# Mixing with the values as weights, the result turned back, and the order of the period around it

## What was changed

- The mixing takes V (keys x 64) as weights and streams 256 queries of the turned probabilities. Heads of even number write partitions 0 to 63 of a bank, those of odd number 64 to 127, in turn. ScalarE copies the two banks to SBUF and TensorE turns them back with four transposes. V loses its 65th column.
- The sum of the softmax comes from the exponentials' `accum_out`; masked keys, whose K is zero, are taken out by their number times exp(-max).
- VectorE evicts the queries in periods whose attended unit is in layer 1 or 2; ScalarE does in the others.
- The mixing stands ahead of the alignment's sums and the feed-forward in the period; the turning for the norm stands behind the turning of the probabilities; the feed-forward writes two banks (7 and 6), half by half. The high parts of a coming batch are made in the middle of the period.
- TensorE's loop jumps between `early` and `late` of a round's first period.

```diff
 def period(it, l, c):
+    def early():
+        step("align_sent", closed)
+        step("scores_0", attend)
+        if few_keys:                  # attended unit in layer 0
+            spread, maxes_0, exps_0, scores_1, maxes_1, values_0, values_out, exps_1, center
+        else:
+            values_0, maxes_0, spread, scores_1, exps_0, values_1, maxes_1, center, exps_1
+        natural, align_taken, queries
+    def late():
+        natural_out
+        queries_out_act if few_keys else values_out, [align_split,] queries_out_dve
+        [centered,] align_low, turn_0, turn_1, turn_2, turn_3, keep, weights, align_rest
+        norm, norm_out, norm_parts, keys, row, keys_out, row_out, [align_split,]
+        mix, mix_out, [normed,] align_turn, align_turn_out, align_out_0, back_0, blend_0
+        [back_1, blend_1,] align_out_1, [align_add,] align_parts, encode_first, align_turned
+        feed_0, [back_1, blend_1,] row_taken, feed_1, feed_out, leak, encode
+        align_scores, align_probs, [align_add]
```

```diff
 def mix(u):                                            # TensorE
-    for s in range(ST):
-        for j in range(HEADS):
-            h = HEAD_OF_SLOT[j]
...
-            for b, (t, n) in enumerate(blocks):
-                mm = pe.matmul(ps[:, BANK_MIX + s, h * VH:(h + 1) * VH], prob_t[0:n, j, b, s * P:(s + 1) * P],
-                               v[u.c][0:n, b, h, :], start=b == 0, stop=b == len(blocks) - 1)
-        mm.then_inc(av_mm, 1)
+    for m in range(DT):
+        for b, (t, n) in enumerate(blocks):
+            for j in (m, m + 2):
+                h = HEAD_OF_SLOT[j]
...
+                rows = slice(DH * (h % 2), DH * (h % 2) + DH)
+                mm = pe.matmul(ps[rows, BANK_MIX + m, 0:S], v[u.c][0:n, b, h, :], prob_t[0:n, j, b, :],
+                               start=b == 0, stop=b == len(blocks) - 1)
+        mm.then_inc(av_mm, 1)
+
+def back(u, m):
+    pe.wait_ge(att_rd, u.n * DT + (m + 1))
+    for s in range(ST):
+        mm = pe.transpose(ps[:, BANK_MIX + m, s * P:(s + 1) * P], att_t[:, m, s * P:(s + 1) * P], ident[:])
+    mm.then_inc(back_mm, 1)

 def exps(u, s):                                        # ScalarE
     act.activation(prob[:, s, j, 0:n], bank2(2 * s + j // 2)[:, j % 2, 0:n], ACT.Exp,
-                   bias=nmax[:, s, j:j + 1]).then_inc(p_rd, 1)
+                   bias=nmax[:, s, j:j + 1], accum_out=p_sum[:, s, j:j + 1]).then_inc(p_rd, 1)
+    if s == ST - 1:
+        act.activation(none_exp[:], nmax[:], ACT.Exp).then_inc(nexp_rd, 1)
+
+def mix_out(u):
+    for m in range(DT):
+        act.wait_ge(av_mm, u.n * DT + (m + 1))
+        act.wait_ge(back_mm, u.n * DT)
+        act.activation(att_t[:, m, :], ps[:, BANK_MIX + m, 0:S], ACT.Copy).then_inc(att_rd, 1)

+def queries_out(u):                                    # VectorE
+    dve.wait_ge(q_mm, u.n + 1)
+    for m in range(DT):
+        ins = dve.tensor_scalar(qt[u.c][:, m, :], bank2(BANK_Q)[:, m, :], cols[:, COL_BQ, u.l, m:m + 1], 0.0, ALU.add, ALU.max)
+    ins.then_inc(q_rd, 1)
+
+def weights(u):
...
+    dve.scalar_tensor_tensor(p_kept[:], none_exp[:], masked[:], p_sum[:], ALU.mult, ALU.add).then_inc(kept_rd, 1)
...
+    dve.reciprocal(rsum[:], p_kept[:]).then_inc(rsum_rd, 1)
...
+    dve.tensor_tensor(rscale[:], rsum[:], keep_q[u.c][:].unsqueeze(2).broadcast_to([P, ST, HEADS]), ALU.mult
+                      ).then_inc(rscale_rd, 1)
```

More of the change, by code:

```diff
@@ L129, in build_program @@
         none_keep = sb("none_keep", [P, 1])
+        some_keep = sb("some_keep", [P, 1])
+        masked = sb("masked", [P, 1])
         keep_v = sb("keep_v", [P, ST])
@@ L136, in build_program @@
         prob_t = sb("prob_t", [P, HEADS, ST, S])
+        p_sum = sb("p_sum", [P, ST, HEADS])
+        none_exp = sb("none_exp", [P, ST, HEADS])
+        p_kept = sb("p_kept", [P, ST, HEADS])
+        rsum = sb("rsum", [P, ST, HEADS])
         rscale = sb("rscale", [P, ST, HEADS])
+        att_t = sb("att_t", [P, DT, S])
         res = sb("res", [P, ST, D])
@@ L307, in period @@
                     closing = None
+                few_keys = attend is not None and attend.l == 0
                 def step(name, u):
@@ L311, in step @@
                         do(name, u)
[L313 to L316, removed]
-                    step("natural", project)
[L319 to L326, removed]
-                    step("natural_out", project)
[L328 to L377, removed]
+                def early():
+                    step("align_sent", closed)
+                    step("scores_0", attend)
+                    if few_keys:
+                        step("spread", feed)
+                        step("maxes_0", attend)
+                        step("exps_0", attend)
+                        step("scores_1", attend)
+                        step("maxes_1", attend)
+                        step("values_0", attend)
+                        step("values_out", attend)
+                        step("exps_1", attend)
+                        step("center", feed)
+                    else:
+                        step("values_0", attend)
+                        step("maxes_0", attend)
+                        step("spread", feed)
+                        step("scores_1", attend)
+                        step("exps_0", attend)
+                        step("values_1", attend)
+                        step("maxes_1", attend)
+                        step("center", feed)
+                        step("exps_1", attend)
+                    step("natural", project)
+                    step("align_taken", opened_at(k - 1))
+                    step("queries", project)
@@ new lines, in late @@
+                def late():
+                    step("natural_out", project)
+                    if few_keys:
+                        step("queries_out_act", project)
+                    else:
+                        step("values_out", attend)
+                        if closing is None:
+                            step("align_split", opening)
+                        step("queries_out_dve", project)
+                    if closing is not None:
+                        step("centered", feed)
+                    step("align_low", closing)
+                    step("turn_0", attend)
+                    step("turn_1", attend)
+                    step("turn_2", attend)
+                    step("turn_3", attend)
+                    step("keep", project)
+                    step("weights", attend)
+                    step("align_rest", closing)
+                    step("norm", feed)
+                    step("norm_out", feed)
+                    step("norm_parts", feed)
+                    step("keys", project)
+                    step("row", project)
+                    step("keys_out", project)
+                    step("row_out", project)
+                    if few_keys or closing is not None:
+                        step("align_split", opening)
+                    step("mix", attend)
+                    step("mix_out", attend)
+                    if closing is not None:
+                        step("normed", feed)
+                    step("align_turn", closing)
+                    step("align_turn_out", closing)
+                    step("align_out_0", closing)
+                    step("back_0", attend)
+                    step("blend_0", attend)
+                    if closing is not None:
+                        step("back_1", attend)
+                        step("blend_1", attend)
+                    step("align_out_1", closing)
+                    if k < 3:
+                        step("align_add", closing)
+                    step("align_parts", opening)
+                    step("encode_first", coming)
+                    step("align_turned", closing)
+                    step("feed_0", feed)
+                    if closing is None:
+                        step("back_1", attend)
+                        step("blend_1", attend)
+                    if feed is not None:
+                        step("row_taken", project)
+                    step("feed_1", feed)
+                    step("feed_out", feed)
+                    step("leak", feed)
+                    step("encode", feed)
@@ L379, in period @@
                     step("align_scores", opening)
                     step("align_probs", opening)
[L381 to L391, removed]
@@ L392, in period, with whole, after_first @@
-                step("encode_first", coming)
-                step("align_parts", opening)
-            def rounds(it):
+                    if k >= 3:
+                        step("align_add", closing)
+                return early, late
+            def whole(it, l, c):
+                for part in period(it, l, c):
+                    part()
+            def after_first(it):
                 for l in range(LAYERS):
                     for c in range(CHAINS):
-                        period(it, l, c)
+                        if (l, c) != (0, 0):
```

(130 more changed lines are left out.)

58 lines of the change are left out of this document (24 added, 34 removed).

## What the kernel has to compute

```python
# 64 batches; x (64, 256, 256), ctx (64, 77, 256); H = 4 heads of 64
def _L0_xattn_ref(target, hidden, trans_W, trans_b):         # the alignment
    attn = softmax(einsum('bsd,btd->bst', hidden, target))
    ti = einsum('bst,btd->bsd', attn, target)
    return tanh(concatenate([hidden, ti], -1) @ trans_W + trans_b) + hidden

def _mha_layer(q, k, v, ...):                                # layer 0: k = v = ctx; layers 1, 2: k = v = q
    Q, K, V = relu(q @ Wq + bq), relu(k @ Wk + bk), relu(v @ Wv + bv)
    scores = einsum('hbqd,hbkd->hbqk', Qh, Kh) / sqrt(dh)
    key_mask = sign(abs(sum(k, -1)))
    scores = where(key_mask == 0.0, NEG, scores)
    attn = softmax(scores) * sign(abs(sum(q, -1)))           # query mask
    out = einsum('hbqk,hbkd->hbqd', attn, Vh)                # the mixing
    return _layer_norm(out + q)                              # ddof = 1
for i in range(3):
    enc = _mha_layer(q, k, v, ...)
    enc = leaky_relu(enc @ Wff[i] + bff[i], 0.2) + enc
    q = k = v = enc
```

## The kernel as it stood

| what | before |
|---|---|
| time, median of 3 runs | 2906.7 us (2903.12 to 2907.01) |
| the profiled execution: its own time / its span | 2900.23 us / 2898.4 us |
| TensorE (PE) busy | 2827.7 us, 98% |
| VectorE (DVE) busy | 2189.0 us, 76% |
| ScalarE (ACT) busy | 1915.6 us, 66% |
| GpSimd (POOL) busy | 1093.0 us, 38% |
| chain that ended last, by engine | PE 82%, DVE 13%, issue 2%, ACT 1% |
| chain, longest lines | L671 17%, L489 13%, L490 11%, L491 11%, L655 9%, L636 9%, L681 4% |
| granted TensorE clock, mean | 0.998 |

### One profiled run, no edit

One profiled execution on the slowest core, in us unless ns is written; L12 is line 12 of the kernel. 1 busy time (PEld: TensorE's weight loads), 2 busy tenths in 40 slices (PEclk: granted clock), 3 DMA queues, 4 the chain that ended last, 5 costly groups with the idle time before them and its releaser, 6 DMA issues.

```text
span 2898.4 us, 72391 instructions
## 1 busy us (share of the span) xinstructions
PE 2827.7 (98%) x23552; PEld 2626.3 (91%) x23552; DVE 2189.0 (76%) x8031; ACT 1915.6 (66%) x5889; POOL 1093.0 (38%) x1540
## 2 busy tenths in 40 slices
PE   7999999999999999999999999999999999999998
PEld 6999999999999999999999999999999999998987
DVE  6777777777777777777777777777777777777776
ACT  4666666666666666666666666666666666666665
POOL 3343434343333334343434334343434343434332
PEclk9999999999999999999999999999999999999999
DMA  3000000000000000000000001010000000000000
GB/s 97 2 30 2 30 5 26 15 17 23 9 24 7 30 1 30 6 26 10 22 15 17 24 7 30 1 30 5 26 5 26 15 17 24 7 18 13 12 2 16
DMA packets 62459, 52.34 MB, mean 18 GB/s; under 512 B 20450, under 2 KB 62114, under 8 KB 62116
## 3 DMA queue, kind: packets, MB, share of 16 engines
q1 hardware_dynamic: 62116, 47.69, 5.3%
HBM read 30.89 MB, written 16.78 MB: 16 GB/s over the span
## 4 chain that ended last, share of the span: by engine, by line
PE 82%; DVE 13%; issue 2%; ACT 1%; DMA 0%; POOL 0%; SPq 0%; DVEq 0%; POOLq 0%; ACTq 0%
PE ps L671 17%; PE ps L489 13%; PE ps L490 11%; PE ps L491 11%; PE ps L655 9%; PE ps L636 9%; PE ps L681 4%; DVE res L994 3%; DVE nmax L961 2%; PE ps L561 2%; PE ps L573 2%; PE ps L513 2%; PE ps L593 2%; DVE bn L971 2%; PE ps L620 1%
## 5 line engine op out<-in xcount | busy, mean ns | idle before, releaser
L789 ACT ACTIVATE prob<-ps,nmax 128x256 f32<-128x256 f32 (+1 forms) x1536 | 520.0, 432 | 434.1 <-DVE nmax L961 434.1
L961 DVE TENSOR_REDUCE nmax<-ps 128x2 f32<-128x512 f32 (+1 forms) x768 | 391.9, 558 | 2.3 <-PE ps L636 1.9
L655 PE MATMUL ps<-ident,prob 128*128 128x128 f32 (+1 forms) x2560 | 310.8, 273 | 0.0
L655 PEld LDWEIGHTS ps<-ident,prob 128*128 128x128 f32 (+1 forms) x2560 | 285.9, 142 | 0.0
L853 POOL TENSOR_TENSOR std<-var,half 128x2 f32<-128x2 f32 x192 | 134.6, 701 | 340.6 <-DVE var L975 340.5
L951 DVE TENSOR_SCALAR none_keep<-any_keep 128x1 f32<-128x1 f32 x192 | 29.6, 154 | 304.4 <-ACT keep_row L774 304.4
L967 DVE COPY prob_t<-ps 128x512 f32<-128x512 f32 (+1 forms) x384 | 225.0, 599 | 34.5 <-PE ps L655 25.8
L489 PE MATMUL ps<-ln_hi,w_hi 128*128 128x256 f32 x768 | 242.2, 315 | 4.5 <-DVE ln_lo L1023 4.5
L849 POOL TENSOR_TENSOR kt_a<-kt_raw,keep_row 128x256 f32<-128x256 f32 (+1 forms) x126 | 73.8, 607 | 416.9 <-ACT keep_row L774 409.5
L809 ACT ACTIVATE ff<-ps,cols 128x256 f32<-128x256 f32 x384 | 161.1, 471 | 96.2 <-PE ps L491 96.1
L849 POOL TENSOR_TENSOR kt_b<-kt_raw,keep_row 128x256 f32<-128x256 f32 (+1 forms) x126 | 73.1, 602 | 401.4 <-ACT keep_row L774 401.4
(11 more groups left out here) (311 smaller groups left out, 9173.8 us busy)
## 6 DMA issues: line engine op xcount, KB each, us to landing
out_t<-final SPq DMA_DIRECT2D x64, 256.0 KB, 2.1
xt_a<-in_x_t SPq DMA_DIRECT2D x21, 256.0 KB
xt_b<-in_x_t SPq DMA_DIRECT2D x21, 256.0 KB
xt_c<-in_x_t SPq DMA_DIRECT2D x21, 256.0 KB
prob_t<-in_w_qkvf SPq DMA_DIRECT2D x6, 512.0 KB, 3.9
ct_a<-in_ctx_t SPq DMA_DIRECT2D x21, 77.0 KB
cn_a<-in_ctx_n SPq DMA_DIRECT2D x21, 77.0 KB
ct_b<-in_ctx_t SPq DMA_DIRECT2D x21, 77.0 KB
```

Source lines behind the costliest of these rows:

```text
L655: mm = pe.transpose(bank2(j)[0:n, b, s * P:(s + 1) * P], prob[:, s, j, t:t + n], ident[:])
L789: act.activation(prob[:, s, j, 0:n], bank2(2 * s + j // 2)[:, j % 2, 0:n], ACT.Exp, bias=nmax[:, s, j:j + 1]).then_inc(p_rd, 1)
L961: dve.tensor_reduce(nmax[:, s, 2 * pair:2 * pair + 2], bank2(2 * s + pair)[:, :, 0:n], AX.X, ALU.max, negate=True).then_inc(max_rd, 1)
```

## Timing with the edit

Change in run time: -6.1%.

The kernel after takes 2726.35 us (median of 4 runs, 2725.56 to 2728.38), the kernel before in the same comparison 2904.96 us: a ratio of 0.9386, 95% interval 0.937 to 0.9402, 178.6 us less. The prediction's 2775 us was 49 us too high, and its range, 2730 to 2880, ends 4 us above the measured time.

What follows compares the result with a forecast made beforehand. TensorE was taken to bound the kernel. From 2907 us, 147 for the mixing's form, 34 for the centred-rows wait and 1 for the jump came off, 45 of new waits came on: 2770, predicted as 2775 us, range 2730 to 2880.

Steps and rivals of the forecast that it cites:

- What bounds the kernel: Whole kernel: TensorE bounds it, busy for 2827.7 of 2898.4 us, with no gap in later-layer periods.
- column halves overlap: Mixing: if halves by columns run side by side as halves by rows do, a later-layer mixing takes 2.12 us, not 3.52.
- The size of the form's gain: Mixing plus four transposes back: 0.96 us saved in each of 128 units, 0.37 in each of 64, together 147 us.
- The first layer's share: First-layer mixing: 1.06 + 0.44 us against 1.87, so 0.37 us saved in each of 64 units.
- The new waits: TensorE's shorter period against more VectorE and ScalarE work, with copies queueing behind those of the keys: 45 us added.
- the gain of the order: Turns of the probabilities now stand ahead of the wait for the centred rows, 34.4 us, which should mostly go.
- The loop jump: TensorE's loop jump, moved amid the period: worth about 1 us.
- The queries on VectorE: VectorE gains the later queries: about 0.8 us of load per unit.
- my fear of ScalarE's queue: ScalarE makes high parts before the next exponentials, and the mixing's copies queue behind the keys'; part of 45 us of waits.
- The way to a slower kernel: Mixing: column halves sharing streamed partitions don't overlap, 65 us lost, 20 us of waits won, about 2950 us; slower 0.18.

## Review

### Why the prediction was right or wrong

The main cause is the form of the mixing. With only that form put back the kernel took 2850.8 us against 2726.4 with it: 124 of the 178.6 us. The form gains because its products write to the two halves of the columns in turn and run in pairs: the two of a pair start 0.007 us apart, a pair every 0.216 us, and a later-layer mixing takes 1.88 us. The remaining 53 us come from the new order of the period with the queries on VectorE, the softmax's sums from the exponentials and the loop jump amid the period, as the same run against the kernel before shows (2850.8 against 2904.2).

- **What bounds the kernel** was read rightly: TensorE was busy for 98% before, and a later-layer period, which had no gap, fell from 14.83 to 13.63 us, which is the mixing's 3.62 less 1.88 us, less 0.54 for turning back and what grew beside it (0.44 was expected).
- **That column halves overlap** was right, and was the step on which the sign seemed to hang. The same eight products with both even heads first, which leaves half of the overlap, took 2.79 us in place of 1.88, and the kernel 2838.1 us in place of 2726.4.
- **The size of the form's gain** was put at 147 us before any wait. The two traces give 12.21 us a round less mixing, 3.02 for turning back, 1.00 and 0.59 for the key row and the feed-forward beside it: 7.60 us, 162 us in 21.3 rounds. The mixing was sized by the scores, at 0.265 us a product; it took 0.235 each, 1.88 us for eight and not 2.12. The halves of rows and of columns are equally fast, one product every 0.216 us in both; on top comes 0.20 us once for a scores step of four and 0.15 us once for a mixing of eight, and dividing by four had made that a price of each product. What grew beside the mixing took half of this back; the net is 15 us of the miss.
- **The first layer's share** was not collected by the form. I counted 0.37 us in each of 64 first-layer units; the periods were 14.22, 14.63 and 13.58 us before, and 14.29, 14.67 and 13.56 after, though the new order with the old mixing had brought them to 13.91, 14.29 and 13.38. ScalarE's copies gave it back: the alignment's sums went from 2.27 to 2.8 or 2.9 us each, waiting for a ScalarE copy. A change of TensorE's order in these periods alone, the turning of the coming rows put between the two steps of the scores, costs TensorE 0.33 us a period and left the time at 2726.2 us: its own work does not set their length.
- **The new waits, put at 45 us**, were the step that failed, together with the gain of the order, put at only the 34 us that TensorE waited for the centred rows and 1 us for the jump. The one new wait of size costs 1.70 us a round, 36 us in all, and everything but the form brought 53 us: together 17 us won, where the prediction had 45 lost and 35 won, which is 10 us lost. That is 27 us of the miss.
- **The loop jump, put at 1 us**, was read from the kernel before, where it stands behind 3.6 us of mixing and hardly shows. In the new order only the last 0.7 us of the feed-forward stand between TensorE's last semaphore wait and that place. With the jump back between two rounds the kernel took 2787.2 us, 61 more, with 43.8 us of TensorE waiting for its own sequencer, and the granted clock at 0.50 for 3.4 us behind 15 of the 16 jumps. So the part prevents a cost that the rest of the change would have made; a row of before could not show it.
- **The queries on VectorE** were counted as load only. With ScalarE evicting all of them the kernel took 2791.6 us, 65 more, 63.0 us of it in the wait for the mixing's copy. This too was prevention, and it is why my fear of ScalarE's queue, right in kind, came out too high.
- **The way to a slower kernel** (column halves that don't overlap, 2950 us) was not taken, and its price stays untested: no run takes the overlap away whole. With both even heads first the kernel took 2838.1 us, still 66 under the kernel before, but there the second and third of the four heads still ran side by side. An estimate from the trace: 16 instructions of 0.216 us and 0.15 once are 3.6 us a later-layer mixing, 8 are 1.9 us a first-layer one, which is about 270 us over the kernel after, near 3000. By this estimate the sign did hang on the overlap, and the order would not have saved it.

The errors were of one sign: 15 us in the form, 27 in the waits and the order, 5 because the sum of 2770 was rounded up to 2775, and 2 because the kernel before took 2905 and not 2907 us beside this one; together 49, and the range left room for 45 below. How the order's 53 us divide was not run part by part: the trace puts 1.58 us a round at queries and keys (the wait for the centred rows ended there), 0.61 at the turning of the coming rows, 0.47 at the scores, 0.59 at the mixing, 0.48 at the key row, 0.56 at the norm and the values, against 1.33 lost at the turns of the probabilities and 0.43 elsewhere. The place of the high parts was not tried by itself.

### What to carry to other kernels

Two products whose weights fill half of the columns each, written to the two halves of the partitions in turn, ran side by side here: order neighbours so that they differ in half. A new, faster step takes its cover with it: look at what its old length hid (another engine's copies, a loop jump, an eviction) and price the change with those uncovered, not with the waits that the old trace shows. When guards against that are part of a change, a trace of before tells their cost as nothing, and only removing them from the new kernel tells their worth. And a step's time divided by its products holds what entering and leaving the step costs: take the spacing of the starts inside it, and add the rest once.

### What the runs showed of the hardware that was not expected

- TensorE's loop jump, with 0.7 us of products between its last semaphore wait and it, left the engine idle for 2.7 us on average (43.8 us, 16 times), and behind 15 of the 16 the granted clock was 0.50 for 3.4 us; behind 3.6 us of mixing, in the kernel before, the same jump left no such wait.
- A float32 product of 64 weight columns and 256 streamed ones is two instructions that start 0.216 us apart. When neighbours alternate column halves the two halves start 0.007 us apart, so a product comes every 0.216 us; products of the scores, alternating row halves, do the same.
- An instruction of the other column half can start ahead of its place in the program: with both even heads first, the third head's first instruction started 0.006 us behind the second head's first and 0.21 ahead of its second, in all 128 later-layer mixings.
- Leaving and entering half-row products once more costs 0.33 us a period, even with no wait for another engine in it, and was absorbed whole by a period that other engines held.
- Each exponential with `accum_out` is followed on ScalarE by a separate read of the accumulator, 322.5 us in all over 1536 of them (210 ns each):

```profile
L851 ACT ACTIVATE prob<-ps,nmax 128x256 f32<-128x256 f32 (+1 forms) x1536 | 625.9, 427 | 61.4 <-DVE nmax L1047 61.4
...
L851 ACT ACTIVATION_READ_ACCUMULATOR prob<-ps,nmax 128x1 f32 x1536 | 322.5, 210 | 0.0
```

Their sum is not ScalarE's added time, as the two lines overlap: together they cover 651.0 us, 131 more than the 520.0 us of the exponentials in the kernel before, or 85 ns for each. ScalarE's busy time as a whole rose by 167.3 us, with 156.6 us of copies of the mixing new and 110 us of queries gone.
